# Cross-attention and feed-forward block on eight cores: first context split between two engines, weight copies in lanes, later looks

## The chip, the cores and the metric

The kernel runs on all 8 cores of one Trainium2 chip. Each core takes 4 of the 32 batch elements and works alone; the weights are read by every core. The metric is the device time of the slowest core in microseconds. The engines are TensorE (PE; its weight loads are PEld), VectorE (DVE), ScalarE (ACT), GpSimd (POOL) and SyncE (SP), which here only issues DMAs and waits.

## The reference

Per batch element, x is 112 rows of 256, the context 375 rows of 256:

```python
x = x + xattn(layernorm(x), ctx)      # 16 heads of 64
#   lat, c = layernorm(x') * w + b, layernorm(ctx) * w + b
#   q = lat @ Wq;  k, v = split(c @ Wkv)
#   softmax(clip(q k^T / 8, -11, 11)) v, then @ Wo + bo
x = x + ffn(layernorm(x))
#   h = silu((x @ w1^T) * s1) * ((x @ w2^T) * s2)      256 -> 1024
#   h = gelu((h @ h1^T) * t1);  h = gelu((h @ h2^T) * t2)   1024 -> 1024
#   return (h @ w3^T) * s3                              1024 -> 256
```

All data are float32. The feed-forward weights w1, w2, h1, h2 and w3 hold -1, 0 and 1, but the kernel doesn't assume it: it looks at their low 16 bits and has a second path for weights that have any.

## The kernel before, in words

**Splitting.** Where both factors are full float32, each is split into a high part (rounded to the format fp32r) and a low part (what is left), and a product is three matmuls. For the feed-forward part the weights are taken as exact in fp32r, if the looks find no low bits, and a product is two matmuls.

**TensorE's order.** It is written out by hand. PROLOGUE is the first element's work: warm-up products with the identity, `transpose_ctx(0)` (six transposes into the banks ("X", 0, 0) and ("X", 0, 1), one for each half of the 256 channels), `WARM_UPS_BETWEEN` more warm-ups, then `first_keys()`: the keys of the first two pairs of heads, which take half k=0 of the context with its high and then its low part, and then half k=1. After it come keys that need the tail (low part) of the weights K1, values, the latents, and queries. Then come eight groups of four pairs of heads (`group(t)`): row sums of the group before (L667), its products with the values (L680), the scores of this one (L655, 48 matmul records), and projections for later groups (L572). The feed-forward part follows: G and H are the products with w1 and w2, M those with h1, N with h2, F with w3 (L778, L844). A unit is one bank of results; a bank is opened again when its reader has emptied it. ("Z", 0) and ("Z", 1) are the sums of the low-bit checks (L730).

**The first context before.** ScalarE's `empty_ctx(0)` (L908) reads bank k, multiplies by the weight, adds the bias and writes `ctx_f`, for k=0 and then k=1. VectorE's `split_ctx(0)` casts it into `ctxT_hi` (L1101) and subtracts for `ctxT_lo` (L1103), half by half. Then VectorE makes the tails K1 and VL (L1236).

**The feed-forward weights.** They lie in DRAM as one array of 128 rows by 22,528 columns. SyncE copies it inside DRAM to `ff_copy` in pieces of `SEGMENT` = 1024 columns (512 KB): first the columns up to `EARLY` (w1, w2, h1: 12 pieces), issued without a wait between them (L457), behind all other first loads. When these have landed and the attention weights have been split, it loads them into `ff_early` in 12 DMAs (L492) and copies the other 10 pieces. When all copies have landed and the last values are projected, it loads h2 in 8 DMAs (L499) and w3 in one (L501).

**The looks.** `look_early` is ScalarE's, over `ff_early` (L948), first behind group 4. `look_late(n)` is VectorE's, over h2 for n < 8 and over w3 for n = 8 and 9 (L1205). Two of them run while VectorE multiplies G and H (`gated(m)`, L1319, and `gated_tail(m)`, L1324, m = 0 to 7): `LOOKS_AFTER = (2, 5)` says behind which m. The others run in the stage of M, two behind each of its first four units. Before the first, VectorE waits for all of h2 and for w3.

Of the kernel before, what the change touches and what calls it, by code (L numbers as in the profile page):

```python
# [7 lines left out]
ALU = mybir.AluOpType  # L8
ACT = mybir.ActivationFunctionType
# [9 lines left out]
SK, H, D = 375, 16, 64  # L19
# [3 lines left out]
KC = DIM // P  # L23
SC, SP_ = 3, SK // 3
SKE = SK + 1
# [12 lines left out]
HC = HID // P  # L38
# [4 lines left out]
FF_COLS = sum(W_COLS.values())  # L43
EARLY = W_FIRST["h2"]
LOOK = 1024
LOOKS_AFTER = (2, 5)
EARLY_LOOKS = EARLY // LOOK
LATE_LOOKS = (FF_COLS - EARLY) // LOOK
WARM_UPS, WARM_UPS_BETWEEN = 18, 4
SMALL_COLS = {"lnc_w": KC, "lnc_b": KC, "lnl_w": KC, "lnl_b": KC, "s1": HC, "s2": HC, "t1": HC, "t2": HC}  # L50
SMALL_FIRST = {n: sum(list(SMALL_COLS.values())[:i]) for i, n in enumerate(SMALL_COLS)}
SMALLS = sum(SMALL_COLS.values())
# [17 lines left out]
LOOKS_BEFORE = {5: 2, 7: 3}  # L70
LOOKS_BEHIND = {4: 2, 5: 3, 6: 2}
FIRST_KEYS = GROUP + 2
SEGMENT = 1024


def group_of(g):
    return g // GROUP


def keys_of(t):  # L80
# [191 lines left out]
def program(nc, io, out):  # L272
    ff_copy = nc.dram_tensor("ff_copy", [P, FF_COLS], F32, kind="Internal").ap()
    with ExitStack() as ctx:
# [23 lines left out]
        def sem(name):  # L298
            return ctx.enter_context(nc.semaphore(name))
# [83 lines left out]
        def early_part(name, chunks):  # L383
# [29 lines left out]
        last_normed, last_head, last_split = sem("last_normed"), sem("last_head"), sem("last_split")  # L413
        x1_ready, x1_stats, x1_mv, x1_rstd, x1_normed = (sem(n) for n in (
            "x1_ready", "x1_stats", "x1_mv", "x1_rstd", "x1_normed"))
        ff_copied, early_in, h2_in, w3_in = sem("ff_copied"), sem("early_in"), sem("h2_in"), sem("w3_in")
        early_looked, late_looked, low_ready, inexact_set = sem("early_looked"), sem("late_looked"), sem("low_ready"), sem("inexact_set")
        gated_heads, hidden_heads, hidden_ready = sem("gated_heads"), sem("hidden_heads"), sem("hidden_ready")
        scaled_rows, summed, stored = sem("scaled_rows"), sem("summed"), sem("stored")
# [8 lines left out]
        def wait_ready(eng, unit):  # L428
            eng.wait_ge(unit_ready, PLACE[unit] + 1)

        def wait_emptied(eng, unit, engine):
            eng.wait_ge(emptied[engine], count(engine, unit))

        def bank(unit):
            return banks[:, banks_of(unit)[0], :]
# [9 lines left out]
        with nc.Block() as block:  # L445
            @block.sync
            def _(sp):
                def load_ctx(e):

                    if e >= len(ctx_in):  # L450
                        sp.wait_ge(ctx_normed, SC * (e + 1 - len(ctx_in)))
                    for rows in (slice(0, WIDE_ROWS), slice(WIDE_ROWS, SP_)):
                        sp.dma_start(ctx_in[e % len(ctx_in)][rows], io["ctx"][e - 1, rows]).then_inc(ctx_loaded[e], 16)

                def copy_ff(first, end):
                    for c in range(first, end, SEGMENT):
                        sp.dma_start(ff_copy[:, c:c + SEGMENT], io["ff"][:, c:c + SEGMENT]).then_inc(ff_copied, 16)  # L457

                def load_kv(n):
                    sp.dma_start(raw_kv[n][:], io["wkv_" + n]).then_inc(kv_in[n], 16)  # L460

                def load_wq(n):
                    sp.dma_start(raw_q[n][:], io["wq"][n]).then_inc(wq_in[n], 16)

                for c in range(SC):
                    sp.dma_start(ctx_in[0][0:WIDE_ROWS, c, :], io["ctx0"][c, 0:WIDE_ROWS, :]).then_inc(chunk_loaded[c], 16)  # L466
                load_kv("K0")
                load_kv("K1")
                load_kv("VL")
                sp.dma_start(x[:], io["x"].rearrange("e n d -> n e d")).then_inc(x_loaded, 16)  # L470
                load_wq(0)
                load_kv("K2")
                load_wq(1)
                load_kv("K3")
                load_wq(2)
                load_wq(3)
                load_ctx(1)
                load_kv("VH")
                sp.dma_start(raw_o[:], io["wo"]).then_inc(wo_in, 16)
                sp.dma_start(bo_rows[:], io["bo"].partition_broadcast(P)).then_inc(bo_in, 16)  # L480
                sp.dma_start(s3_rows[:], io["s3"].partition_broadcast(P)).then_inc(s3_in, 16)
                load_ctx(2)
                load_ctx(3)
                copy_ff(0, EARLY)

                for n in KV_COLS:
                    sp.wait_ge(tails[n], 1)
                sp.wait_ge(wo_cut, 2)
                wait_ready(sp, ("Q", PAIRS - 1))
                sp.wait_ge(ff_copied, 16 * (EARLY // SEGMENT))  # L490
                for c in range(0, EARLY, SEGMENT):
                    sp.dma_start(early[:, c:c + SEGMENT], ff_copy[:, c:c + SEGMENT]).then_inc(early_in, 16)  # L492
                copy_ff(EARLY, FF_COLS)

                sp.wait_ge(ff_copied, 16 * (FF_COLS // SEGMENT))
                wait_ready(sp, ("V", E - 1) + V_HIGH[-1])
                for k in range(HC):
                    first = W_FIRST["h2"] + k * HID
                    sp.dma_start(h2_tile[:, k, :], ff_copy[:, first:first + HID]).then_inc(h2_in, 16)  # L499
                sp.wait_ge(scores_ready, 2 * E * PAIRS)  # L500
                sp.dma_start(w3_tile[:], ff_copy[:, W_FIRST["w3"]:].rearrange("p (k n) -> p k n", k=HC)).then_inc(w3_in, 16)  # L501
# [50 lines left out]
            def _(pe):  # L552
# [56 lines left out]
                def first_keys():  # L609

                    spaces = [open_unit(("K", 0, m)) for m in range(2)]
                    for k in range(KC):
                        pe.wait_ge(head_done, k + 1)
                        for m, ps in enumerate(spaces):
                            w = slice(m * P, (m + 1) * P)
                            nc.tensor.matmul(ps[:, 0:SKE], wkv_hi[:, k, w], ctxT_hi[0][:, k, :], start=k == 0, stop=False)  # L616
                            nc.tensor.matmul(ps[:, 0:SKE], wkv_lo[:, k, w], ctxT_hi[0][:, k, :], start=False, stop=False)
                        wait_emptied(pe, ("X", 0, k), "D")
                        for m, ps in enumerate(spaces):
                            w = slice(m * P, (m + 1) * P)  # L620
                            last = nc.tensor.matmul(ps[:, 0:SKE], wkv_hi[:, k, w], ctxT_lo[0][:, k, :], start=False,
                                                    stop=k == KC - 1)
                            if k == KC - 1:
                                last.then_inc(unit_ready, 1)

                def project_v(e, half, c):
# [277 lines left out]
            def _(act):  # L904
                def empty_ctx(e):
                    for k in range(KC):
                        wait_ready(act, ("X", e, k))
                        nc.scalar.activation(ctx_f[:, k, :], bank(("X", e, k))[:, 0:SK], ACT.Identity,  # L908
                                             scale=lnc_w[:, k:k + 1], bias=lnc_b[:, k:k + 1]).then_inc(act_emptied, 1)

                def empty_k(e, m):
                    wait_ready(act, ("K", e, m))
                    nc.scalar.copy(keys[:, m, :], bank(("K", e, m))[:, 0:SK]).then_inc(act_emptied, 1)  # L913
# [26 lines left out]
                def look_early(times):  # L940

                    if looks["n"] == 0:
                        act.wait_ge(early_in, 16 * (EARLY // SEGMENT))
                    for n in range(looks["n"], looks["n"] + times):
                        half = early[:, n * LOOK:(n + 1) * LOOK].bitcast(U16).rearrange("p (n w) -> p n w", w=2)[:, :, 0]
                        if n:
                            act.wait_ge(early_looked, n)
                        nc.scalar.activation(seen[:].bitcast(BF16), half, ACT.Identity, accum_out=low_parts[:, n:n + 1]  # L948
                                             ).then_inc(early_looked, 1)
                    looks["n"] += times  # L950
# [29 lines left out]

                head("K0")
                act.wait_ge(smalls_in, 16)
                empty_ctx(0)
                head("K1")
                head("VL")

# [86 lines left out]
            def _(dve):  # L1073
# [24 lines left out]
                def split_ctx(e, chunks=range(KC)):  # L1098
                    for k in chunks:
# [3 lines left out]
                        nc.vector.tensor_tensor(ctxT_lo[e % 2][:, k, 0:SK], ctx_f[:, k, :], ctxT_hi[e % 2][:, k, 0:SK],  # L1103
                                                ALU.subtract).then_inc(dve_emptied, 1)

                def latent_stats():
                    dve.wait_ge(x_loaded, 16)
                    for e in range(E):
                        nc.vector.bn_stats(x_stats[0:NQ, e, :], x[:, e, :]).then_inc(x_stats_done, 1)
# [97 lines left out]
                def look_late(n):  # L1207
                    if n == 0:
                        dve.wait_ge(h2_in, 16 * HC)
                        dve.wait_ge(w3_in, 16)  # L1210
                    if n < HC:
                        part = h2_tile[:, n, :]
                    else:
                        rows = LOOK // DIM
                        part = w3_tile[:, (n - HC) * rows:(n - HC + 1) * rows, :].rearrange("p k n -> p (k n)")
                    look(EARLY_LOOKS + n, part)
# [33 lines left out]
                ctx_stats(0)  # L1250
                normalise_ctx(0)
                tail("K0")
                split_ctx(0)
                tail("K1")
                tail("VL")
                latent_stats()
# [139 lines left out]
```

## Time and profile before

| | us |
|---|---|
| median of the runs shown | 244.26 (244.03 to 244.47) |
| the profiled execution | 243.85 |
| span of the slowest core (3) in it | 242.1 |
| spans of cores 0, 1, 2, 4, 5, 6, 7 | 237.4, 237.4, 237.2, 236.6, 239.4, 240.8, 240.8 |
| TensorE busy, core 3 | 229.9 (95%) |
| VectorE busy | 151.6 (63%) |
| ScalarE busy | 110.8 (46%) |
| GpSimd busy | 61.3 (25%) |
| DMA queue q1 (SyncE's data) | 29.51 MB, 52% of 16 engines |

Times in the trace are counted from the start of the span. A matmul's record overlaps its neighbour's, so work is read from the distance of starts. The granted clock is 1.00 at full speed (2.4 GHz) and 0.50 at half (1.2 GHz). A DMA queue's share is what its packets took of the time of all 16 DMA engines in the window. A row of the table by stretches reads: from:to, length, then busy us and (number of records started) of PE, PEld, DVE, ACT and POOL, then the granted clock, the DMA engines' busy share and GB/s. Queue q8 carries TensorE's instructions, which come in packets of 16 KB.

### The profile page before, as it was taken

What the parts mean: (1) busy time and instruction counts of PE and PEld (TensorE: products, weight loads), DVE (VectorE), ACT (ScalarE), POOL (GpSimd) and SP (SyncE); (2) the same over time, 40 slices, a digit from 0 to 9 for tenths busy, and PEclk for the clock granted to TensorE, in tenths of its full rate; (3) what the DMA queues carried; (4) which work ended last, traced back from release to release, by engine and by line L of the source; (5) the groups of instructions that cost most, each with busy time, mean ns of one, the idle gap of its engine ahead of it and who ended that gap; (6) DMA issues with size and microseconds to landing.
All of it is one profiled execution on the core that took longest, in us unless ns stands there. A gap on an engine that the chain in (4) does not pass through costs nothing.

```text
span 242.1 us, 4709 instructions; the slowest of 8 cores (236.6 to 242.1 us)
## 1 busy us (share of the span) xinstructions
PE 229.9 (95%) x1892; PEld 210.2 (87%) x1892; DVE 151.6 (63%) x289; ACT 110.8 (46%) x197; POOL 61.3 (25%) x123
## 2 busy tenths in 40 slices
PE   7699999699999999999999999999999999999991
PEld 7588899579989989899898998899888998999991
DVE  1698687950880997916969249965497993232342
ACT  2278687325453552667669488118265122122100
POOL 1000386197180095720643605000000000000000
PEclk9999999959999999999999999999999999999999
DMA  6999999999649999999800000299400000000002
GB/s 115 240 323 273 202 160 162 166 161 156 165 127 286 302 263 188 162 159 165 265 4 1 3 0 4 56 285 338 190 3 0 0 0 3 0 0 0 3 4 79
DMA packets 10067, 30.33 MB, mean 125 GB/s; under 512 B 1230, under 2 KB 2757, under 8 KB 9788
## 3 DMA queue, kind: packets, MB, share of 16 engines
q1 hardware_dynamic: 9368, 29.51, 52.0%
q10 hardware_dynamic: 676, 0.49, 0.8%
q8 instruction: 17, 0.28, 0.5%
q14 instruction: 6, 0.05, 0.1%
HBM read 29.54 MB, written 11.99 MB: 172 GB/s over the span
## 4 chain that ended last, share of the span: by engine, by line
PE 80%; DMA 8%; DVE 4%; SPq 2%; issue 2%; ACT 0%; DVEq 0%
PE banks L572 36%; PE banks L778 19%; PE banks L655 10%; PE banks L680 7%; DMA w<-ff_copy 6%; PE banks L844 3%; PE banks L667 3%; DMA ctx_in<-in_ctx_dram 2%; SPq L499 2%; DVE full L1319 1%; PE banks L580 1%; DVE a_lo L1324 1%; PE banks L616 0%; SPq L466 0%; PE banks L590 0%
## 5 line engine op out<-in xcount | busy, mean ns | idle before, releaser
L523 POOL TENSOR_TENSOR sums<-probs 125x224 f32<-125x224 f32 x30 | 24.7, 822 | 58.3 <-DVE probs L1128 55.4
L959 ACT ACTIVATE probs<-banks 125x672 f32<-125x672 f32 x32 | 21.7, 732 | 17.5 <-PE banks L655 17.5
L1134 DVE RECIPROCAL rden<-banks 128x448 f32<-128x448 f32 (+1 forms) x8 | 22.2, 2781 | 11.7 <-PE banks L667 11.7
L1128 DVE TENSOR_SCALAR probs<-probs 125x672 f32<-125x672 f32 x32 | 23.8, 784 | 5.6 <-ACT probs L959 4.6
L1065 ACT ACTIVATE full<-banks,smalls 128x448 f32<-128x448 f32 x16 | 10.0, 635 | 36.7 <-PE banks L778 36.7
L655 PE MATMUL banks<-q_full,keys 64*125 64x112 f32 x384 | 24.0, 276 | 2.1 <-issue 2.1
L655 PEld LDWEIGHTS banks<-q_full,keys 64*125 64x125 f32 x384 | 22.3, 188 | 3.6 <-issue 2.6
L778 PE MATMUL banks<-a_hi,ff_early 128*128 128x448 f32 x64 | 23.6, 368 | 0.6 <-ACT gate L1048 0.3
L525 POOL TENSOR_TENSOR sums<-sums,probs 125x224 f32<-125x224 f32 x30 | 23.5, 782 | 2.4
L778 PE MATMUL banks<-b_hi,h 128*128 128x448 f32 x64 | 23.3, 364 | 0.0
L778 PE MATMUL banks<-b_lo,h 128*128 128x448 f32 x64 | 23.3, 364 | 0.0
L778 PE MATMUL banks<-a_lo,ff_early 128*128 128x448 f32 x64 | 23.2, 362 | 0.0
L917 ACT COPY v<-banks 125x512 f32<-125x512 f32 x24 | 14.1, 587 | 17.7 <-PE banks L572 17.7
L913 ACT COPY keys<-banks 128x375 f32<-128x375 f32 x32 | 15.1, 474 | 15.3 <-PE banks L572 14.8
L572 PE MATMUL banks<-wkv_hi,ctxT_hi 128*125 128x512 f32 x48 | 20.8, 434 | 0.0
L572 PE MATMUL banks<-ctxT_hi,wkv_hi 128*128 128x376 f32 x60 | 20.2, 336 | 0.0
L572 PE MATMUL banks<-ctxT_hi,wkv_lo 128*128 128x376 f32 x60 | 20.1, 334 | 0.0
L572 PE MATMUL banks<-ctxT_lo,wkv_hi 128*128 128x376 f32 x60 | 20.0, 333 | 0.0
L572 PE MATMUL banks<-wkv_hi,ctxT_lo 128*125 128x512 f32 x48 | 19.9, 415 | 0.0
L572 PE MATMUL banks<-wkv_lo,ctxT_hi 128*125 128x512 f32 x48 | 19.8, 413 | 0.0
L680 PE MATMUL banks<-probs,v 125*64 125x112 f32 x360 | 18.6, 259 | 0.0
L680 PEld LDWEIGHTS banks<-probs,v 125*64 125x64 f32 x360 | 17.6, 137 | 0.0
(161 smaller groups left out, 485.0 us busy)
## 6 DMA issues: line engine op xcount, KB each, us to landing
ff_copy<-in_ff_dram SPq DMA_DIRECT2D x22, 512.0 KB, 30.5
ff_early<-ff_copy SPq DMA_DIRECT2D x12, 512.0 KB, 12.2
h<-ff_copy SPq DMA_DIRECT2D x8, 512.0 KB, 10.2
ctx_in<-in_ctx_dram SPq DMA_DIRECT2D x3, 360.0 KB
raw_kv_K<-in_wkv_K_dram SPq DMA_DIRECT2D x4, 256.0 KB, 7.0
raw_q<-in_wq_dram SPq DMA_DIRECT2D x4, 256.0 KB, 8.4
raw_o<-in_wo_dram SPq DMA_DIRECT2D x1, 1024.0 KB, 12.0
w<-ff_copy SPq DMA_DIRECT2D x1, 1024.0 KB, 14.6
```

The lines of the kernel that those rows point to most:

```text
L523: nc.gpsimd.tensor_tensor(total, p[:, :, 0, :], p[:, :, 1, :], ALU.add).then_inc(half_summed, 1)
L525: nc.gpsimd.tensor_tensor(total, total, p[:, :, 2, :], ALU.add).then_inc(chunks_summed, 1)
L572: last = nc.tensor.matmul(out, a, b, start=start and n == 0, stop=stop and n == len(passes) - 1)
L655: last = nc.tensor.matmul(banks[0:SP_, slot_bank(g, h), c * NQ:(c + 1) * NQ], keys[rows, m, c * SP_:(c + 1) * SP_], q_full[rows, m, e * NQ ...
L680: last = nc.tensor.matmul(ps[h * D:(h + 1) * D, n * NQ:(n + 1) * NQ], v[:, c, 2 * (g % PAIRS) + h, :], probs[:, g % PROBS, h, c, :], start ...
L778: made = nc.tensor.matmul(ps[:, cols], w_of(w[:, k, m * P:(m + 1) * P]), x_of(part[i][:, k, cols]), start=first and i == 0, stop=last and ...
L913: nc.scalar.copy(keys[:, m, :], bank(("K", e, m))[:, 0:SK]).then_inc(act_emptied, 1)
L917: nc.scalar.copy(v[:, c, 8 * half:8 * half + 8, :], bank(("V", e, half, c))[0:SP_, :].rearrange("p (h d) -> p h d", d=D)).then_inc(act_emp ...
L959: nc.scalar.activation(probs[:, g % PROBS].rearrange("p h c n -> p h (c n)"), banks[0:SP_, first:first + 2, 0:SC * NQ], ACT.Exp).then_inc( ...
L1065: nc.scalar.activation(full[:, m % 2, :], bank((name, m))[:, 0:ROWS], ACT.Gelu, scale=s[:, m:m + 1]).then_inc(act_emptied, 1)
L1128: nc.vector.tensor_scalar(p, p, float(np.exp(-CLIP)), float(np.exp(CLIP)), ALU.max, ALU.min).then_inc(clipped, 1)
L1134: nc.vector.reciprocal(rden[:, cols], bank(("S", t))[:, cols]).then_inc(rden_ready, 1)
```

## The change

- The first context: VectorE multiplies, adds and rounds each half from its bank into `ctxT_hi`, k=0 first. ScalarE writes `ctx_f` for k=1 first and then for k=0, when VectorE is done with that bank. The two low parts come last, k=1 and then k=0. `first_keys` takes both high halves first and then the low parts in the same order. One warm-up less.
- Copies in pieces of 512 columns (256 KB) in three lanes: piece n is issued when piece n-3 has landed, each lane with a semaphore of its own. Early loads in two lanes of 1024 columns.
- The two looks in the G/H stage stand behind m=5 and m=7; w3 is waited for at the first look that reads it.

```diff
-LOOKS_AFTER = (2, 5)
+LOOKS_AFTER = (5, 7)
-WARM_UPS, WARM_UPS_BETWEEN = 18, 4
+WARM_UPS, WARM_UPS_BETWEEN = 18, 3
-SEGMENT = 1024
+COPY, COPY_LANES = 512, 3
+LOAD, LOAD_LANES = 1024, 2
+def in_lane(lane, lanes, segments):
+    return 16 * len(range(lane, segments, lanes))
...
                 def copy_ff(first, end):
-                    for c in range(first, end, SEGMENT):
-                        sp.dma_start(ff_copy[:, c:c + SEGMENT], io["ff"][:, c:c + SEGMENT]).then_inc(ff_copied, 16)
+                    for n in range(first // COPY, end // COPY):
+                        lane = n % COPY_LANES
+                        if n >= COPY_LANES:
+                            sp.wait_ge(ff_copied[lane], in_lane(lane, COPY_LANES, n))
+                        part = slice(n * COPY, (n + 1) * COPY)
+                        sp.dma_start(ff_copy[:, part], io["ff"][:, part]).then_inc(ff_copied[lane], 16)
+                def wait_copied(cols):
+                    for lane, copied in enumerate(ff_copied):
+                        sp.wait_ge(copied, in_lane(lane, COPY_LANES, cols // COPY))
+                def load_early():
+                    for n in range(EARLY // LOAD):
+                        lane = n % LOAD_LANES
+                        if n >= LOAD_LANES:
+                            sp.wait_ge(early_in[lane], in_lane(lane, LOAD_LANES, n))
+                        part = slice(n * LOAD, (n + 1) * LOAD)
+                        sp.dma_start(early[:, part], ff_copy[:, part]).then_inc(early_in[lane], 16)
...
 first_keys, inside the loop over k (high part of half k; the low part moves out):
-                        wait_emptied(pe, ("X", 0, k), "D")
+                    for n, k in enumerate((1, 0)):
+                        wait_emptied(pe, ("X", 0, n), "D")
                         for m, ps in enumerate(spaces):
                             w = slice(m * P, (m + 1) * P)
-                            last = nc.tensor.matmul(ps[:, 0:SKE], wkv_hi[:, k, w], ctxT_lo[0][:, k, :], start=False,
-                                                    stop=k == KC - 1)
+                            last = nc.tensor.matmul(ps[:, 0:SKE], wkv_hi[:, k, w], ctxT_lo[0][:, k, :], start=False, stop=n == 1)
...
+                def empty_first_ctx():
+                    for n, k in enumerate((1, 0)):
+                        wait_ready(act, ("X", 0, k))
+                        if n == 1:
+                            act.wait_ge(head_done, 1)
+                        nc.scalar.activation(ctx_f[:, k, :], bank(("X", 0, k))[:, 0:SK], ACT.Identity,
+                                             scale=lnc_w[:, k:k + 1], bias=lnc_b[:, k:k + 1]).then_inc(act_emptied, 1)
...
+                def split_first_ctx():
+                    dve.wait_ge(smalls_in, 16)
+                    for k in range(KC):
+                        wait_ready(dve, ("X", 0, k))
+                        if k == 1:
+                            wait_emptied(dve, ("X", 0, 0), "A")
+                        nc.vector.tensor_scalar(ctxT_hi[0][:, k, 0:SK], bank(("X", 0, k))[:, 0:SK], lnc_w[:, k:k + 1], lnc_b[:, k:k + 1],
+                                                ALU.mult, ALU.add).then_inc(head_done, 1)
+                    for n, k in enumerate((1, 0)):
+                        wait_emptied(dve, ("X", 0, n), "A")
+                        if n == 0:
+                            dve.wait_ge(head_done, 2)
+                        nc.vector.tensor_tensor(ctxT_lo[0][:, k, 0:SK], ctx_f[:, k, :], ctxT_hi[0][:, k, 0:SK],
+                                                ALU.subtract).then_inc(dve_emptied, 1)
...
                 def look_late(n):
                     if n == 0:
                         dve.wait_ge(h2_in, 16 * HC)
+                    if n == HC:
                         dve.wait_ge(w3_in, 16)
```

## Rows read from the trace of the kernel before

**Rows 1.** Chain of waits of core 3: start us, us, piece.
```profile
39.72 1.06 PE banks L667 x16
...
45.69 2.10 issue
...
59.95 0.92 PE banks L667 x16
...
77.89 0.92 PE banks L667 x16
...
92.42 0.92 PE banks L667 x16
...
200.13 0.12 PE banks L730 x2
```
**Rows 2.** Chains of waits of core 4 and of core 7, same columns.
```profile
44.78 1.28 issue
...
44.25 3.13 issue
```
**Rows 3.** Table of three stretches of core 3 (columns: section on the profile).
```profile
20.20:45.10 24.90, 24.90 (x239) 22.79 (x239) 19.74 (x31) 17.95 (x33) 11.67 (x23) 1.00 0.99 182
45.10:59.60 14.50, 12.40 (x57) 10.56 (x54) 6.47 (x15) 5.34 (x10) 11.12 (x24) 0.76 0.95 160
...
178.20:202.20 24.00, 23.73 (x119) 21.41 (x118) 20.46 (x32) 7.76 (x12) 0.00 (x0) 1.00 0.00 1
```
**Rows 4.** DMA queues in 22 to 44.9, 45 to 47, 201 to 203: packets, MB, share.
```profile
DMA packets 1309, 3.86 MB, mean 169 GB/s; under 512 B 154, under 2 KB 361, under 8 KB 1304
q1 hardware_dynamic: 1309, 3.86, 98.3%
...
q8 instruction: 1, 0.02, 5.8%
...
q8 instruction: 1, 0.02, 2.8%
```
**Rows 5.** DMA issues of the whole span: KB each, median us to landing.
```profile
ff_copy<-in_ff_dram SPq DMA_DIRECT2D x22, 512.0 KB, 30.5
```
**Rows 6.** VectorE's timeline, core 3: start us, us, what, [idle before <-releaser].
```profile
173.54 1.22 DVE L1205 TENSOR_REDUCE low_parts<-h 128x1 f32<-128x1024 uint16 x1 [3.58 <-DMA w<-ff_copy]
174.68 0.68 DVE L1319 SCALAR_TENSOR_TENSOR full<-banks,smalls,gate 128x448 f32<-128x448 f32 x1
...
178.50 1.22 DVE L1205 TENSOR_REDUCE low_parts<-h 128x1 f32<-128x1024 uint16 x1
```
**Rows 7.** Chain of waits of core 2.
```profile
57.25 0.92 PE banks L667 x16
...
195.51 0.12 PE banks L730 x2
```
**Rows 8.** Timeline of the head, core 3.
```profile
11.41 1.22 ACT L908 ACTIVATE ctx_f<-banks,smalls 128x375 f32<-128x375 f32 x2 [2.95 <-PE banks L580]
12.11 0.35 DVE L1101 CAST ctxT_hi<-ctx_f 128x375 fp32r<-128x375 f32 x1 [0.58 <-ACT ctx_f L908]
...
12.49 0.55 DVE L1103 TENSOR_TENSOR ctxT_lo<-ctx_f,ctxT_hi 128x375 fp32r<-128x375 f32 x1
...
12.61 0.41 PE L616 MATMUL banks<-ctxT_hi,wkv_hi 128*128 128x376 f32 x1 [0.30 <-DVE ctxT_hi L1101]
...
13.81 0.69 DVE L1236 TENSOR_TENSOR wkv_lo<-raw_kv_K,wkv_hi 128x512 fp32r<-128x512 f32 x1
...
14.57 0.19 PEld L572 LDWEIGHTS banks<-ctxT_hi,wkv_hi 128*128 128x128 f32 x1
```
**Rows 9.** Timeline of SyncE's queue and ScalarE, core 3.
```profile
67.30 7.10 SPq L492 DMA_DIRECT2D ff_early<-ff_copy  x12
...
107.33 1.06 ACT L948 ACTIVATE seen<-ff_early 128x1024 bf16<-128x1024 uint16 x1
...
153.40 5.40 SPq L499 DMA_DIRECT2D h<-ff_copy  x8
```

More of the change, by code:

```diff
@@ L415, in program @@
             "x1_ready", "x1_stats", "x1_mv", "x1_rstd", "x1_normed"))
-        ff_copied, early_in, h2_in, w3_in = sem("ff_copied"), sem("early_in"), sem("h2_in"), sem("w3_in")
+        ff_copied = [sem("ff_copied%d" % n) for n in range(COPY_LANES)]
+        early_in = [sem("early_in%d" % n) for n in range(LOAD_LANES)]
+        h2_in, w3_in = sem("h2_in"), sem("w3_in")
         early_looked, late_looked, low_ready, inexact_set = sem("early_looked"), sem("late_looked"), sem("low_ready"), sem("inexact_set")
@@ L489, in _ @@
                 wait_ready(sp, ("Q", PAIRS - 1))
-                sp.wait_ge(ff_copied, 16 * (EARLY // SEGMENT))
-                for c in range(0, EARLY, SEGMENT):
-                    sp.dma_start(early[:, c:c + SEGMENT], ff_copy[:, c:c + SEGMENT]).then_inc(early_in, 16)
+                wait_copied(EARLY)
+                load_early()
                 copy_ff(EARLY, FF_COLS)
-                sp.wait_ge(ff_copied, 16 * (FF_COLS // SEGMENT))
+                wait_copied(FF_COLS)
                 wait_ready(sp, ("V", E - 1) + V_HIGH[-1])
@@ L617, in first_keys @@
                             nc.tensor.matmul(ps[:, 0:SKE], wkv_lo[:, k, w], ctxT_hi[0][:, k, :], start=False, stop=False)
-                        wait_emptied(pe, ("X", 0, k), "D")
+                    for n, k in enumerate((1, 0)):
+                        wait_emptied(pe, ("X", 0, n), "D")
                         for m, ps in enumerate(spaces):
                             w = slice(m * P, (m + 1) * P)
-                            last = nc.tensor.matmul(ps[:, 0:SKE], wkv_hi[:, k, w], ctxT_lo[0][:, k, :], start=False,
-                                                    stop=k == KC - 1)
-                            if k == KC - 1:
+                            last = nc.tensor.matmul(ps[:, 0:SKE], wkv_hi[:, k, w], ctxT_lo[0][:, k, :], start=False, stop=n == 1)
+                            if n == 1:
                                 last.then_inc(unit_ready, 1)
@@ L909, in empty_ctx @@
                                              scale=lnc_w[:, k:k + 1], bias=lnc_b[:, k:k + 1]).then_inc(act_emptied, 1)
+                def empty_first_ctx():
+                    for n, k in enumerate((1, 0)):
+                        wait_ready(act, ("X", 0, k))
+                        if n == 1:
+                            act.wait_ge(head_done, 1)
+                        nc.scalar.activation(ctx_f[:, k, :], bank(("X", 0, k))[:, 0:SK], ACT.Identity,
+                                             scale=lnc_w[:, k:k + 1], bias=lnc_b[:, k:k + 1]).then_inc(act_emptied, 1)
                 def empty_k(e, m):
@@ L942, in look_early @@
                     if looks["n"] == 0:
-                        act.wait_ge(early_in, 16 * (EARLY // SEGMENT))
+                        for lane, loaded in enumerate(early_in):
+                            act.wait_ge(loaded, in_lane(lane, LOAD_LANES, EARLY // LOAD))
                     for n in range(looks["n"], looks["n"] + times):
@@ L982, in _ @@
                 act.wait_ge(smalls_in, 16)
-                empty_ctx(0)
+                empty_first_ctx()
                 head("K1")
@@ L1252, in _ @@
                 tail("K0")
-                split_ctx(0)
+                split_first_ctx()
                 tail("K1")
```

## The prediction

> **What bounds the kernel now.** I read the span of the slowest core first, then the chain of waits that ended last, and in it only the places where TensorE does not follow itself. The profiled run took 243.85 us, of which core 3's span is 242.1; the median of the runs shown is 244.26, so 0.4 us go on top of whatever comes out of this trace. TensorE is busy 95% of the span. The little that is left lies in three places, and the change touches each.
>
> Place A is one stop early in the second group of heads. In the chain of core 3, the stretch from the first row-sum product of group 0 (39.72) to that of group 1 (59.95) takes 20.23 us, while the same stretch two groups on, with the same instructions, takes 92.42 - 77.89 = 14.53 [rows 1]. The loss is 5.70 us, of which 2.10 us are a stop that the chain calls "issue", in which no engine or DMA releases TensorE. It comes after 42 of the 48 score products, in the middle of a pair of heads, where the code has no wait. Cores 4 and 7 have it too, 1.28 and 3.13 us long, the shortest and the longest of the eight cores [rows 2]. The rest of the 5.70 is the clock: between 45.1 and 59.6 the granted clock averages 0.76, half speed for a part of it after that stop and full speed before [rows 3]. So a stop of 2.1 us cost nearly three times itself on core 3; where no slow clock follows, it costs its own length.
>
> What is it waiting for? TensorE's instructions arrive by DMA in packets of their own (queue q8, "instruction"). In a stretch where nothing else moves, one packet comes per 119 or so matmuls (178.2 to 202.2) [rows 3] and takes 2.8% of 32 engine-microseconds, 0.9 us. The packet that starts at 45.1 (the start found by narrowing the window) takes 5.8%, 1.9 us, and TensorE goes on at 47.8, 0.8 us after it ends [rows 4]. Between 22 and 44.9 no instruction packet moves at all, although 239 matmuls are worked off from 20.2 to 45.1, two packets' worth [rows 3, 4]. I read this as a packet due about half-way, near 33 us, that stood some 8 to 12 us behind data. The data are copies of the feed-forward weights from DRAM to DRAM: the 16 engines are 98.3% busy at 169 GB/s [rows 4], and a copy of 512 KB, which at this rate takes 3.1 us, lands 30.5 us after its issue [rows 5]. About ten copies stand in the rings at once.
>
> Place B is the wait for w3. VectorE stops 3.58 us at its first look (173.54) until a DMA of w3 has landed, and TensorE runs out of scaled rows [rows 6]. From the row sums of group 1 to the second check bit core 3 takes 200.13 - 59.95 = 140.18 us, core 2, whose w3 came earlier, 195.51 - 57.25 = 138.26 [rows 1, 7]. B costs 1.92 us.
>
> Place C is the head. TensorE's first key product starts at 12.61, after ScalarE has scaled the first half (from 11.41) and VectorE rounded it (from 12.11) [rows 8]. From there on TensorE has no gap worth naming until place A.
>
> **The copies in lanes (place A).** The 22 copies of 512 KB become 44 of 256 KB of which at most three are under way. What can stand in front of an instruction packet shrinks from ten copies (30 us) to three pieces of 256 KB, at 169 GB/s 4.7 us at most and 3 us on average while one lane is between pieces. Against the 8 to 12 us read above, the packet starts at least 8 - 4.7 = 3.3 us earlier. The longest stop was 3.13, so all of them go, and with them the slow clock. Gain on core 3: 5.70 us. Bounds: nothing, if the packet's lateness has another cause, to 5.70; I take the upper end because the stop's place in the code is the same in every core while its length follows the packet. Dropping one of the four warm-up products moves the packets' boundaries by an instruction or two only, so they still fall into that group.
>
> The Trainium skill ("DMA: Bandwidth & Descriptors", section "Queues, rings and completion order") says that each DMA engine takes turns between the queue rows at packet granularity, which speaks against this part: a fetch would wait for one packet of the copy queue and never for its depth. By that rule the pieces of half the size halve only this one wait. The 24.9 us with one packet where two were due [rows 3, 4] disagree with it, but they do not prove the depth; it is the first rival.
>
> What the lanes cost: SyncE waits for the piece three back before each issue. These waits stand ahead of all later issues of its queue, the early loads, the late copies and the h2 and w3 loads. The budget: DRAM copying starts at about 22 us and the first 6.3 MB were there at 67.30, when the early loads are issued [rows 4, 9]: 45 us for 24 pieces, 1.88 us a piece. If latency rules instead, three lanes give 4.7/3 = 1.6 us a piece at the rate above; if a row of 2 KB occupied an engine as long as one of 4 KB, it is 3.75. I take 1.88, near the lower bound, since three pieces in flight still leave 16 engines with work. The early loads, now alone, 12 of 512 KB two at a time: the eight such loads of h2 and w3, ten times 512 KB, took the 20.1 us from their first issue at 153.40 to 173.5 [rows 6, 9], 2.0 us each with a full ring; with two lanes I take 2.3, so 27 us. ScalarE first looks at them at 107.33 [rows 9], which becomes 101.5 once the 5.9 us of A and C are gone. 22 + 45 + 27 = 94 us: 7 us to spare. The 20 late pieces end at 94 + 38 = 132 us; they are due when the last V is projected, at 153.4 before [rows 9], 147.5 now. So the lanes cost nothing as long as a piece takes under (101.5 - 22 - 27)/24 = 2.2 us.
>
> **The looks (place B).** look_late(0) no longer waits for w3 and moves from behind m=2 to behind m=5, look_late(1) to behind m=7. In core 3 the look behind m=5 ran at 178.50; without the 3.58 us of waiting and without a look of 1.14 us (173.54 to 174.68) ahead of it, it falls at 173.8, after even w3 had landed at 173.5 [rows 6]. So nothing waits. The look itself was hidden in core 2 at its old place; at m=7 it delays the last low part by 1.1 us, which TensorE needs only as the eighth of eight steps of 0.8 us in the first two hidden units. Gain 1.92 us on core 3, range 1.5 to 1.92. If w3 lands later than now it doesn't matter: it is awaited at the ninth look only.
>
> **The first context (place C).** VectorE now scales and rounds half 0 straight from its bank while ScalarE scales half 1. An instruction of this form isn't in the trace; the cast of 375 columns starts at 12.11 and its follower at 12.49, about 0.35 us; the subtraction takes 0.55; the 448-column multiply that reads a bank takes 0.68 [rows 6, 8]. I take 0.55. Then: half 0 rounded 11.43 to 11.98, half 1 12.1 to 12.65 (its bank is free when ScalarE is done at 12.05), the low part of half 1 to 13.2, of half 0 to 13.75, and the K1 tail, which began at 13.81, begins at 13.65. TensorE starts its keys at 12.12, 0.49 earlier, and its order (both high halves, then the low ones) meets no wait. But the next units need the K1 tail, which TensorE took up 0.07 us after it ended (14.50 to 14.57) [rows 8], so only VectorE's 0.17 us get through. Gain 0.17; with 0.35 us per rounding it is 0.49, with 0.68 it is -0.1. Dropping one warm-up of four only keeps it from standing in front of the keys.
>
> **Sum.** 5.70 + 1.92 + 0.17 = 7.79 us off core 3: 242.1 becomes 234.3. The next highest, cores 6 and 7 (240.8), had stops at least as long (core 7's is the longest of all [rows 2]) and lose as much, so core 3, whose context landed late, still sets the end. From the profiled run 243.85 - 7.79 = 236.06, on the scale of the median 244.26 - 7.79 = 236.5.
>
> **Rivals.**
> (1) The stop shrinks but stays, as it would if a fetch waits for what is at the head of the ring and not for its depth: a 256 KB piece in place of 512 KB saves at most 1.6 us of wait, 0.8 on average. The spread of the stops, 1.28 to 3.13, about one such wait, speaks for it; the missing packet speaks against. Core 3 then keeps about 1.3 us of stop and may or may not keep the 3.6 us of slow clock: 236.5 + 1.3 = 237.8 without, 241.4 with. As all eight cores would have to escape the slow clock, I put it at 239.5.
> (2) The stop isn't touched at all, because the engines are as full as before and the packet's own 1.9 us are what counts: only B and C are gained, 244.26 - 2.1 = 242.2.
> (3) Slower: the small pieces with waits fall behind. It is one mechanism, the time per piece, and decides first at ScalarE's look (2.2 us) and at the h2 loads ((147.5 - 22 - 27)/44 = 2.2 too). Above that the h2 loads start late, and since they land only just in time now, each microsecond goes into the end. It eats the whole gain at 2.2 + 7.8/44 = 2.4 us a piece. At 2.5 us: 22 + 27 + 110 = 159, 12 us late, 248 us. For it: the upper bound of 3.75, and that each piece pays issue and landing before its lane goes on. Against: three pieces hold 4.7 us of work for engines that are 98.3% busy now [rows 4].
>
> **How the numbers follow.** Forecast 0.55, 236.5, by itself 235.5 to 237.5 (B short, C between -0.1 and 0.49, another core last). Rival 1 0.22, 237.5 to 241.5. Rival 2 0.11, 242.2. Rival 3 0.09, 246 to 260. The remaining 0.03 is that something I don't see takes it all, about 244. To leave out no more than 2 in 10 the range goes from 235.3 to 241.5. A measurement of this kernel can tell about 0.2% (0.5 us) from nothing. Faster: the first three cases, 0.88; same 0.03; slower 0.09.
>
> **What would show it.** Right: no "issue" stop in the score products of group 1 on any core; a granted clock of 1.00 from 45 to 60; an instruction packet between 30 and 42 us; group 1 as long as group 3, 14.5 us; VectorE's first late look with no DMA wait; first key product near 12.1 but the first K1 product only 0.1 to 0.2 us earlier; early copies done by 70, DMA traffic until about 132 in place of 120. Wrong: ScalarE's first early look released by a DMA, h2 loads issued by anything but the last V projection, or a stop that has moved to another group with another share of the traffic.

## The result, and the profile after

The changed kernel takes 236.33 us (median of 10 runs), the kernel before 244.2 (median of 10): 0.9705 of it, with an interval of 0.9665 to 0.9745. The forecast was 236.5. In one of the ten runs one die (four of the eight cores) ran at a lower clock (265.41 us); it is left out of the ratio, and where a run below had this in nearly all its executions, stretches of single cores are compared and not times. The profiled execution of the changed kernel took 235.78 us, 234.0 of them the span of core 0.

The page of the changed kernel: span, busy time by engine, and the 40 slices of TensorE's granted clock and the DMA engines' share.

```profile
span 234.0 us, 4733 instructions; the slowest of 8 cores (231.3 to 234.0 us)
PE 225.0 (96%) x1890; PEld 206.7 (88%) x1890; DVE 151.3 (65%) x289; ACT 110.9 (47%) x197; POOL 61.8 (26%) x123
PEclk9999999999999999999999999999999999999999
DMA  6999866777567777676670000699400000000002
```

The slice at half speed is gone, the same bytes are moved with the DMA engines mostly 60 to 80% busy where they were mostly 90% and more, and they are at it until about 120 us as before. Now the chain of waits of core 0 (start us, us, piece), to be held against [rows 1]:

```profile
9.28 1.09 PE banks L606 x6
11.20 0.41 PE banks L642
...
13.68 6.49 PE banks L598 x30
...
38.92 1.05 PE banks L693 x16
...
53.62 0.92 PE banks L693 x16
...
136.28 0.92 PE banks L693 x16
...
191.86 0.12 PE banks L756 x2
```

Group 1 takes 53.62 - 38.92 = 14.70 us (20.23 before, 14.50 to 14.70 over the eight cores), and no core's chain has an "issue" piece in it. From the row sums of group 6 to the second check bit it is 191.86 - 136.28 = 55.58 on every core within 0.03; before, core 3 needed 57.5 there and core 2 55.6.

The two slowest cores side by side, stretch by stretch, between the same instructions in both (worked out from the chains and the timelines of each):

| stretch, us | before, core 3 | after, core 0 | difference |
|---|---|---|---|
| start of the span to the first transpose | 10.34 | 9.28 | -1.06 |
| to the first K1 product | 4.40 | 4.39 | -0.01 |
| to the row sums of group 0 | 24.98 | 25.25 | +0.27 |
| group 1 (place A) | 20.23 | 14.70 | -5.53 |
| to the row sums of group 6 | 82.66 | 82.66 | 0 |
| to the second check bit (place B) | 57.52 | 55.58 | -1.94 |
| to VectorE's last sum | 37.85 | 37.87 | +0.02 |
| to the end of the span | 4.12 | 4.27 | +0.15 |
| sum | 242.1 | 234.0 | -8.1 |

The first line is not the change: the first context rows landed 1 us later on core 3 of that execution. The order of the cores differs from execution to execution; over the eight cores the first transpose starts at 8.8 to 10.3 us before and 8.6 to 9.4 after. The last line matters too: from VectorE's last sum to the end of the span it is 3.7 to 4.6 us on some cores (before: six of eight, after: cores 0, 2 and 5) and 2.3 to 2.7 on the others. After the change VectorE's last sums end within 0.9 us of each other on all cores, so it is this end that makes cores 0 and 2 the slowest. No run here shows what decides it.

The rows of the instruction packets that answer to [rows 3, 4], core 0 after: the first two are the table from one packet's start to the next (columns as in [rows 3]), the third queue q8 in 39.5 to 41.5.

```profile
24.70:39.90 15.20, 15.20 (x127) 13.72 (x126) 10.68 (x18) 11.89 (x22) 11.81 (x23) 1.00 0.71 196
...
39.90:47.90 8.00, 8.00 (x110) 7.22 (x108) 7.83 (x11) 4.33 (x8) 1.41 (x2) 1.00 0.77 160
...
q8 instruction: 1, 0.02, 3.0%
```

The packet takes 3.0% of 32 engine-microseconds, 1.0 us (1.9 before on core 3). It comes 127 matmuls after the packet ahead of it, and the next one 110 later. Before, the late packet came 239 matmuls after the one ahead of it on core 3 [rows 3], and 140 to 240 on the eight cores: core 3, from which the prediction read, is at the far end. A copy now lands 5.0 us after its issue (KB each, median us to landing; 30.5 in [rows 5]):

```profile
ff_copy<-in_ff_dram SPq DMA_DIRECT2D x44, 256.0 KB, 5.0
```

### The profile page after: what moved, and what is told of

The parts are those of the page before. It is cut to its first block, busy times and chain, and to the rows that moved or that the text cites. A ratio compares the mean times of both kernels' runs of the same rounds, so it can differ in the third digit from the quotient of the medians.

```text
span 234.0 us, 4733 instructions; the slowest of 8 cores (231.3 to 234.0 us)
## 1 busy us (share of the span) xinstructions
PE 225.0 (96%) x1890; PEld 206.7 (88%) x1890; DVE 151.3 (65%) x289; ACT 110.9 (47%) x197; POOL 61.8 (26%) x123
## 4 chain that ended last, share of the span: by engine, by line
PE 92%; DVE 3%; DMA 2%; issue 0%; SPq 0%
PE banks L598 38%; PE banks L804 27%; PE banks L681 10%; PE banks L706 7%; PE banks L870 3%; PE banks L693 3%; DMA ctx_in<-in_ctx_dram 2%; PE banks L606 1%; PE banks L725 0%; PE banks L716 0%; PE banks L748 0%; PE banks L642 0%; SPq L493 0%; PE banks L616 0%; PE banks L648 0%
## 5 line engine op out<-in xcount | busy, mean ns | idle before, releaser
L1180 DVE TENSOR_SCALAR probs<-probs 125x672 f32<-125x672 f32 x32 | 23.1, 760 | 4.5 <-ACT probs L995 3.3
L681 PE MATMUL banks<-q_full,keys 64*125 64x112 f32 x384 | 23.0, 273 | 0.0
L681 PEld LDWEIGHTS banks<-q_full,keys 64*125 64x125 f32 x384 | 21.6, 186 | 1.3 <-issue 0.3
L598 PE MATMUL banks<-wkv_hi,ctxT_hi 128*125 128x512 f32 x48 | 19.8, 412 | 0.0
L598 PE MATMUL banks<-wkv_hi,ctxT_lo 128*125 128x512 f32 x48 | 19.0, 395 | 0.0
L598 PE MATMUL banks<-wkv_lo,ctxT_hi 128*125 128x512 f32 x48 | 18.9, 394 | 0.0
## 6 DMA issues: line engine op xcount, KB each, us to landing
h<-ff_copy SPq DMA_DIRECT2D x8, 512.0 KB, 10.3
```

Of the source, the lines that this page charges most:

```text
L598: last = nc.tensor.matmul(out, a, b, start=start and n == 0, stop=stop and n == len(passes) - 1)
L681: last = nc.tensor.matmul(banks[0:SP_, slot_bank(g, h), c * NQ:(c + 1) * NQ], keys[rows, m, c * SP_:(c + 1) * SP_], q_full[rows, m, e * NQ ...
L1180: nc.vector.tensor_scalar(p, p, float(np.exp(-CLIP)), float(np.exp(CLIP)), ALU.max, ALU.min).then_inc(clipped, 1)
```

## The experiments

**The three parts, each alone and one undone.** The edits: (a) the kernel before with only the lanes, (b) with only the looks, (c) with only the first context; (d) the changed kernel with the first context undone.

```diff
 (b)
-LOOKS_AFTER = (2, 5)
+LOOKS_AFTER = (5, 7)
                     if n == 0:
                         dve.wait_ge(h2_in, 16 * HC)
+                    if n == HC:
                         dve.wait_ge(w3_in, 16)
 (d), in the changed kernel
-WARM_UPS, WARM_UPS_BETWEEN = 18, 3
+WARM_UPS, WARM_UPS_BETWEEN = 18, 4
-                empty_first_ctx()
+                empty_ctx(0)
-                split_first_ctx()
+                split_ctx(0)
```

Lanes alone, as expected:

> The kernel before with only the copy and load lanes. If the stop in group 1 comes from the depth of the copy ring, it is gone: no issue stop in the score products, the stretch from the row sums of group 0 to those of group 1 is 14.5 to 14.7 us on all cores, an instruction packet starts near 39 us, and the time is 244.2 minus about 5.5, 238.7 (the w3 wait of about 2 us stays: 57.5 us from the row sums of group 6 to the second check bit). If the packet only waits for the head of the ring, stops of 0.5 to 2 us stay and the time is 240 to 242.

Looks alone:

> The kernel before with only the later looks and the later wait for w3. My theory: 55.6 us from the row sums of group 6 to the second check bit on every core (57.5 before), the stop in group 1 as before (1.3 to 3.1 us), time 244.2 - 2 = 242.2. Rival: the wait was also cover for something else, and the gain is under 1 us.

First context alone:

> The kernel before with only the first-context part. From the changed kernel's trace I now expect a small loss in the head: first transpose to the first K1 product 4.39 us (4.41 before), from there to the row sums of group 0 25.26 (25.0 to 25.07 before), so 0.2 us more; time within 0.2% of 244.2. Rival (the forecast's step): 0.17 us less.

First context undone:

> The changed kernel with the first-context part undone (four warm-ups again). If that part costs 0.2 us: first transpose to the row sums of group 0 is 29.4 in place of 29.65, and the time is 236.1 or less. If the longer head came from the lanes (first copies or loads landing at other times) it stays 29.65.

The times of these four (medians 251.08, 251.09, 251.91 and 249.62 us, beside 252.74 for the kernel before) decide nothing; I read the stretches of cores 0 to 3, whose granted clock averaged 0.99 to 1.00. Those without a stop or a wait repeat to 0.1 us.

| us, cores 0 to 3 | first transpose to row sums of group 0 | group 1 | group 6 to second check bit |
|---|---|---|---|
| lanes alone | 29.38 to 29.47 | 14.54 to 14.73 | 56.5 to 58.1 |
| looks alone | 29.35 to 29.40 | 18.75 to 19.58 | 55.59 to 55.61 |
| first context alone | 29.52 to 29.66 | 15.76 to 19.36 | 55.6 to 57.9 |
| first context undone | 29.38 to 29.50 (30.8 on core 1, which waited for x from DRAM) | 14.50 to 14.69 | 55.59 to 55.61 |

The chain of core 3 with the looks alone: the stop is there and the w3 stretch (195.86 - 140.25 = 55.61) is short.

```profile
37.98 1.05 PE banks L667 x16
...
43.93 2.92 issue
...
57.56 0.92 PE banks L667 x16
...
140.25 0.92 PE banks L667 x16
...
195.86 0.12 PE banks L730 x2
```

And of core 3 with the lanes alone: no stop in group 1 (52.55 - 38.01 = 14.54), and the two late looks are in the chain again (the 1.05 and the 0.96), as in the kernel before: VectorE holds TensorE there.

```profile
38.01 0.92 PE banks L693 x16
52.55 0.92 PE banks L693 x16
...
166.42 1.05 issue
...
171.47 0.96 issue
```

Each part changes its own stretch and leaves the others. The first context costs 0.15 to 0.25 us, where it was to bring 0.17.

**Depth or piece size.** The same copies in three more forms: 256 KB with no wait between them (the rest as in the kernel before), three lanes of 512 KB, and eight lanes of 256 KB (the rest as in the changed kernel).

```diff
 no lanes (in "lanes alone")
-                        if n >= COPY_LANES:
+                        if n >= COPY_LANES and first < 0:
 512 KB (in the changed kernel)
-COPY, COPY_LANES = 512, 3
+COPY, COPY_LANES = 1024, 3
 eight lanes (in the changed kernel)
-COPY, COPY_LANES = 512, 3
+COPY, COPY_LANES = 512, 8
```

> The kernel before with copies of 256 KB but no wait between them (early loads in two lanes). Depth theory: as many bytes stand in the ring as before, the instruction packet starts near 44 us and the stop of 1.3 to 3 us stays, group 1 16 to 20 us. Head-of-ring theory: small pieces alone do it, no stop, group 1 14.5 to 14.7 us.

> The changed kernel with three lanes of 512 KB: 1.5 MB at once in place of 0.75, about 9 us of copying. Depth theory: the packet due near 33 us starts at 39 to 42, later than with 256 KB pieces (38.6 to 40.1) but before 44, so the stop is under 1 us or gone. Head-of-ring theory: as before the change, stops of 1.3 to 3 us, since the pieces are as large.

> The changed kernel with eight lanes of 256 KB: 2 MB at once, 12 us of copying. Depth theory: the packet is late again and starts at 42 to 45 us, stops of 0 to 3 us come back on some cores. Head-of-ring theory: no stop.

In these three runs and in the next experiment every core's stretch before group 0's sums is 1.6 us longer than in the others (granted clock 0.93 to 0.95 in 30 to 42 us on core 0). The times (medians 247.19, 241.15 and 241.42 us, beside 247.21 for the kernel before) decide nothing, and only the stops and the packets are read. The fifth table row is the changed kernel with another place for the looks, from the next experiment: it ran beside these three, so packet starts are to be held against it. In each table row: the start of the instruction packet at the place of the stop (found by narrowing the window), over the cores.

| copies | most of it at once | packet starts, us | cores with a stop | stops, us |
|---|---|---|---|---|
| before: 512 KB, no lanes | about 10 pieces, 5 MB | 43.6 to 45.1 | 8 of 8 (and one of 0.28 in group 2) | 1.28 to 3.13 |
| 256 KB, no lanes | as before | 43.3 to 47.4 | 7 of 8 | 0.26 to 3.47 |
| 256 KB, 8 lanes | 2 MB | 39.3 to 45.8 | 3 of 8 (and one of 0.89 in group 2) | 0.87 to 2.24 |
| 512 KB, 3 lanes | 1.5 MB | 40.5 to 45.6 | 2 of 8 | 0.66, 0.94 |
| 256 KB, 3 lanes, beside these | 0.75 MB | 38.5 to 41.3 | 0 of 8 | none |
| 256 KB, 3 lanes (the change) | 0.75 MB | 38.2 to 40.3 | 0 of 8 | none |

The longest of each, with the score products ahead of it, from the chains of core 2 with 256 KB and no lanes, and of core 1 with eight lanes:

```profile
43.50 2.58 PE banks L681 x42
46.08 3.47 issue
```

```profile
43.83 2.59 PE banks L681 x44
46.42 2.24 issue
```

Two things tie the stop to the packet. In all 22 stops of the first four table rows TensorE goes on 0.7 to 1.5 us after a packet's end. And in group 1 the stop comes behind 42 of the 48 score products in the forms with the old head, but behind 44 in those with the new one (the first context alone too), which has a warm-up product fewer ahead of it. That is what one would see if it sits where the instructions that have arrived end.

Halving the piece does nothing by itself; the stops and the late packets go as the bytes in flight get fewer. Three pieces of 512 KB are as many pieces, and as many rows, as three of 256 KB, and yet two cores stop. The engines' busy share doesn't order the cases: with three lanes of 512 KB core 2 has a stop after 30 to 42 us at 67% busy, core 1 has none after the same window at 91%. This settles it against the first rival.

The Trainium skill ("DMA: Bandwidth & Descriptors", section "Queues, rings and completion order") says that each DMA engine takes turns between the queue rows after each packet. By that alone the form with small pieces and no lanes should have been as good as the change; seven cores with a stop disagree, and the measurement decides. What the rings do inside isn't shown by any of these traces.

**Was it the look's place or w3?** The changed kernel with `LOOKS_AFTER = (2, 5)`.

> The changed kernel with the two looks back behind m=2 and m=5, but w3 still awaited only at the ninth look. h2 is waited for at the first. If only w3 was late, the stretch from the row sums of group 6 to the second check bit stays 55.6 us; if h2 itself lands later than the look behind m=2 wants it, VectorE waits 1 to 3 us there and the stretch is 56 to 57 us.

The stretch stays 55.58 to 55.68 us on all eight cores. VectorE does wait for h2 on four of them, longest on core 1:

```profile
166.81 1.22 DVE L1257 TENSOR_REDUCE low_parts<-h 128x1 f32<-128x1024 uint16 x1 [1.73 <-DMA h<-ff_copy]
```

A wait of 1.73 us here costs 0.1, one of 3.58 us [rows 6] costs 1.9: TensorE has units in hand for about 1.7 us. The trace of the kernel before says the same eight times over: VectorE waits 0.98 to 4.21 us at its first late look there, and the stretch is longer than 55.6 us by that wait less 1.6 to 1.7 us, and by nothing on core 2 with 0.98. So moving the wait for w3 is what gains; the new places are a reserve.

**A repair for the head.** GpSimd makes the K1 tail, with the new and with the old first context; beside them the changed kernel and the form (d).

```diff
                 split_first_ctx()
-                tail("K1")
...
                 pool.wait_ge(set_up, 4 + 2)
+                pool.wait_ge(heads["K1"], 1)
+                w = kv_part("K1")
+                nc.gpsimd.tensor_tensor(wkv_lo[:, :, w], raw_kv["K1"][:], wkv_hi[:, :, w], ALU.subtract).then_inc(tails["K1"], 1)
```

> The changed kernel with the tail of the weights K1 made by GpSimd, which is idle then, in place of VectorE. If TensorE's start of the K1 products is held by VectorE's chain (two roundings of 0.67 us, two low parts, K1 tail), it moves up: first key product to first K1 product 2.1 to 2.2 us in place of 2.47, first transpose to the row sums of group 0 29.2 to 29.3 us in place of 29.65, time 0.4 us below the changed kernel. Rival: GpSimd takes about 1 us for it or slows VectorE beside it, and the head is as long as before or longer.

> The same with the first-context part undone. TensorE was just not held at K1 there, so first key product to K1 stays 2.13 us; VectorE is 0.6 us earlier for what follows, and the stretch to the row sums of group 0 goes from 29.4 to about 29.3 us.

> The changed kernel with the first-context part undone, now beside the changed kernel on one chip: head 29.4 us on all cores that aren't kept by a DMA, 0.2 us less time than the changed kernel if the slowest core shows it; the forecast's step says 0.17 us more.

> The changed kernel as it is, as the yardstick of the three others: head 29.65 us, group 1 14.5 to 14.7 us with no stop, 55.6 us from the row sums of group 6 to the second check bit, about 0.97 of the kernel before.

The rival held. GpSimd and VectorE in core 1 of the first of them:

```profile
12.28 1.66 POOL L566 TENSOR_TENSOR wkv_lo<-raw_kv_K,wkv_hi 128x512 fp32r<-128x512 f32 x1 [10.49 <-ACT wkv_hi L1008]
...
13.08 1.94 DVE L1292 TENSOR_TENSOR wkv_lo<-raw_kv_VL,wkv_hi 128x1024 fp32r<-128x1024 f32 x1 [0.28 <-ACT wkv_hi L1008]
```

GpSimd takes 1.66 us for what VectorE does in 0.69 [rows 8], and VectorE's own tail beside it 1.94 in place of 1.22. First key product to K1 is 3.00 us (2.47), with the old context 2.91 (2.13). None of it comes back: from the first transpose to the row sums of group 1 it is 44.6 to 44.8 us (44.1 to 44.3 in the changed kernel), with the old context 44.7 to 45.1 (43.9 to 44.1), there also because TensorE waits for GpSimd's own sums of group 0 (0.29 us on core 0). Times: 236.42 and 236.44 us, the changed kernel beside them 236.33, 0.9678 of the kernel before (0.9619 to 0.9737). Neither is better.

With the first context undone, the head is 29.26 to 29.50 us over eight cores, and 29.53 to 29.65 on seven cores of the changed kernel beside it. The eighth, core 5, needed 31.2: TensorE worked through its first keys at half speed there (the table of 11.2 to 14.6 us, granted clock 0.50), right behind the transposes and the warm-up products between, and it has the longest span of the eight, 235.3 us.

```profile
11.20:14.60 3.40, 3.39 (x12) 3.13 (x11) 3.11 (x6) 2.70 (x6) 0.00 (x0) 0.50 1.02 314
```

This bears on the changed kernel's times. Its three longest in the result, 236.76 to 236.90 us (265.41 aside), are the three whose slowest core has a mean granted clock of 0.989, about that of this core 5 (0.988); no other core of those runs is below 0.992. Only this one is profiled, so that the three had the same head is an inference. Whether the warm-up product left out or the new order makes it likelier isn't shown.

The two times of the form (d) that can be compared are 235.19 and 235.86 us, the changed kernel's four 235.63 to 237.05. By the trace (d) is about 0.2 us better than the change; the times are too few and too wide to show that.

## Why the prediction was right, and where it missed

**Place A was right in cause and size.** Forecast 5.70 us on core 3, found 5.53 between the slowest cores. No stop, group 1 as long as group 3, and a granted clock of 1.00 from 45 to 60 us on all eight cores.

The sum that led there had two terms off, and they cancelled. I read a lateness of 8 to 12 us from a packet "due near 33 us", because 239 matmuls lay between two packets on core 3. The change moved the packet's start from 43.6 to 45.1 down to 38.2 to 40.3, about 5 us, and it then comes 107 to 131 matmuls after the one before on seven of the eight cores (56 on core 2, whose first was late). So, if the packet of the changed kernel is on time, it was due near 39 us and 5 us late. The prediction took off 4.7 us for the three pieces that can still stand in front: 5 - 4.7 = 0.3 us would not have covered the longest stop, 3.13. What saved the step is that the lanes leave far less of a wait than those 4.7. The mechanism held, the margin of 3.3 us in it was luck. The first rival predicts stops that stay, and none did; the run with small pieces and no lanes shows why.

**The lanes cost nothing, as forecast, but not with 7 us to spare.** First copies done at 64.26 on core 0 (1.76 us a piece from 22; forecast 1.88) and 63.8 to 69.9 over the cores, where it was 63.3 to 67.8 before. ScalarE's first look is at 100.1 to 101.1 (forecast 101.5) with no DMA wait, and the h2 loads go out at 147.08 (forecast 147.5), released by the last values:

```profile
64.26 24.39 SPq L484 DMA_DIRECT2D ff_early<-ff_copy  x12
88.70 31.32 SPq L470 DMA_DIRECT2D ff_copy<-in_ff_dram  x20
147.08 4.67 SPq L525 DMA_DIRECT2D h<-ff_copy  x8
```

The late copies' last piece is issued at 120, where I gave them until 132. The early loads are the tight place. The last of them was to be there at 94; it lands at 92.9 on core 0, but at 100.7 on core 2 and 101.0 on core 5 (issued at 95.1 and 94.9, landing 5.6 and 6.1 us later), where the look begins at 100.83 and 101.09. The forecast counted neither a slow core nor the landing of the last load. In the second run with the first context undone ScalarE's look on core 4 had to wait for the last load, which is one of the prediction's own signs of being wrong:

```profile
100.94 1.06 ACT L984 ACTIVATE seen<-ff_early 128x1024 bf16<-128x1024 uint16 x1 [1.06 <-DMA ff_early<-ff_copy]
```

It cost TensorE nothing there: the group is as long as the same group on the other cores. So the third rival's first deadline was nearer than I said.

**Place B was right**: 1.92 forecast, 1.94 found, and the cause, the wait for w3, is shown by the looks alone together with the looks at their old place.

**Place C missed its sign.** Forecast 0.17 us gained, found 0.15 to 0.25 lost. Three terms failed. Core 0's head after, timeline (answers to [rows 8]):

```profile
10.46 1.35 ACT L943 ACTIVATE ctx_f<-banks,smalls 128x375 f32<-128x375 f32 x2 [2.68 <-PE banks L606]
...
10.39 0.66 DVE L1149 TENSOR_SCALAR ctxT_hi<-banks,smalls 128x375 fp32r<-128x375 f32 x1
...
11.23 0.67 DVE L1149 TENSOR_SCALAR ctxT_hi<-banks,smalls 128x375 fp32r<-128x375 f32 x1 [0.18 <-ACT ctx_f L943]
...
12.93 0.68 DVE L1289 TENSOR_TENSOR wkv_lo<-raw_kv_K,wkv_hi 128x512 fp32r<-128x512 f32 x1
...
13.67 0.19 PEld L598 LDWEIGHTS banks<-ctxT_hi,wkv_hi 128*128 128x128 f32 x1 [0.30 <-DVE wkv_lo L1289]
```

The rounding from a bank takes 0.67 us, not 0.55; I had 0.68 as the upper end, and should have gone by it, as it was the only row with a bank as a source and scalars by row. The second rounding also starts later than I had it, 1.95 us after the first transpose in place of 1.76; it waits 0.18 us for ScalarE, which now takes the later of the two banks first. So VectorE starts the K1 tail 3.65 us after the first transpose, later than before (3.47) and not earlier (3.31 in the forecast).

And the step left out what a wait costs TensorE. Before, the K1 products followed the keys without a gap. Now TensorE starts its keys 0.35 us earlier after the first transpose (1.92 in place of 2.27), loses that again, 0.10 of it at the second half and the rest in waiting for the K1 tail, and starts K1 where it did before (4.39, 4.40). But its first product after the wait is followed after 0.28 us in place of 0.17. This restart at K1, and 0.07 more at K2's first products, which VectorE releases too, are 0.18 of the 0.27 us by which the stretch from K1 to group 0's sums grew on these two cores.

**Which core sets the end** was forecast as core 3 by its late start. In the profiled run it is core 0; the highest and the next are 234.0 and 233.9. Core 3 itself went from 242.1 to 231.5. The forecast took its late start, 10.34 us, and its long end, 4.12, over unchanged. No core started that late after the change, which alone takes 1 us off, C lost 0.4 us against the forecast, and the slowest core had the long end again (4.27; 2.3 to 2.5 on five cores). That the total came so near is partly luck.

## What to carry to other kernels

A stop of TensorE inside a run of equal products, at the same instruction on every core and with no releaser, was a late instruction packet here: look at the instruction queue's packets in that window, on every core and not only on the slowest, and compare the stop's end with the packet's. Bulk copies that nobody waits for soon should be issued so that only little is under way, 0.75 MB here. It costs nothing while the deadline holds, which has to be reckoned for the slowest core and with the last landing in it. The stop that it removes can be followed by a stretch at half clock which costs more than itself. Before a step is moved to an engine earlier in a chain, ask whether the engine behind it has work in hand until then: an early start that ends in a wait is a loss.

## What the runs showed of the hardware that I had not expected

- The DMA engines' busy share didn't say what they could move. Between 30 and 42 us core 0's data queue was 93.7% busy before and 72.2% after, and the core moved 165 and 178 GB/s; over the eight cores it is 159 to 171 GB/s at 93 to 97% before, 153 to 180 at 57 to 74% after. Eight lanes of the same pieces moved 156 to 185 GB/s at 73 to 90% on cores 0 to 3, no lanes 163 to 174 at 90 to 93%. The share goes up with what is in flight, the rate hardly moves with it.
- A stop of 2.58 us (cores 1 and 5 before) was followed by full clock, one of 1.82 us (core 0) by half speed for 3.4 us. How long the stop is doesn't decide alone.
- GpSimd's subtraction of 128x512 beside VectorE's of 128x1024 made the latter 1.6 times as long (1.94 to 1.22 us).
